# Order of the vector engine's quantisation steps in the FP4 feed-forward stage of an eight-stage block kernel

## What was changed

The generator gets one more point to stop at, behind the reciprocal of the scales. VectorE then runs an item as: product; maximum, scale, half scale and reciprocal of the gated values; the whole token quantisation of item n+1; three more steps of the gated values (normalise, exponent mask, add); the residual of item n-1; the remaining five steps. On GpSimd the signs of the gated values come first, then those of the tokens, then the copy of the item two ahead; before it was copy, tokens, gated values. No instruction that computes is added or removed. In the first item there is no residual, in the last no token quantisation.

```diff
--- before.py
+++ after.py
@@ -736,6 +736,7 @@
         nc.vector.tensor_scalar(self.half[:, :, :], self.scale[:, :, :], 0.5, None, ALU.mult).then_inc(sg[name + "_half"], 1)
         dve.wait_ge(sg[name + "_half"], n + 1)
         done(nc.vector.reciprocal(self.amax[:, :, :], self.half[:, :, :]))
+        yield
         dve.wait_ge(sg[name + "_mag"], n + 1)
         done(nc.vector.tensor_tensor(self.mag[:, :, :], self.mag[:, :, :], self.amax[:, :, :].to_broadcast(shape), ALU.mult))
         yield
@@ -843,11 +844,11 @@
                 qx.pool(pool, 0)
 
             def item(n, j, nxt=2):
+                qh.pool(pool, n)
+                if nxt:
+                    qx.pool(pool, n + 1)
                 if nxt == 2:
                     fixed(n + 2, j)
-                if nxt:
-                    qx.pool(pool, n + 1)
-                qh.pool(pool, n)
 
             run(pool, first, item)
 
@@ -981,19 +982,21 @@
         @block.vector
         def _(dve):
 
-            def quantize_tokens(n):
+            def tokens_quantized(n):
                 dve.wait_ge(sg["h_tok"], n + 1)
-                for _ in qx.dve(dve, n, h_tok[:, :, :], hq[:, :, :].rearrange(blocked, b=16), n):
-                    pass
+                return qx.dve(dve, n, h_tok[:, :, :], hq[:, :, :].rearrange(blocked, b=16), n)
 
             def hidden(n):
                 dve.wait_ge(sg["silu"], n + 1)
                 wait(dve, sg["qh_sign"], n)
                 nc.vector.tensor_tensor(hid[:, :, :], gate[:, :, :], ps_u[:, :, 0:I], ALU.mult).then_inc(sg["hid"], 1)
 
-            def quantize_hidden(n):
+            def hidden_quantized(n):
                 dve.wait_ge(sg["hid"], n + 1)
-                for _ in qh.dve(dve, n, hid[:, :, :].rearrange(blocked, b=16), hidq[:, :, :].rearrange(blocked, b=16), IT * n):
+                return qh.dve(dve, n, hid[:, :, :].rearrange(blocked, b=16), hidq[:, :, :].rearrange(blocked, b=16), IT * n)
+
+            def steps(of, count=None):
+                for _ in itertools.islice(of, count):
                     pass
 
             def residual(n):
@@ -1010,17 +1013,19 @@
                         next(weights, None)
 
                 ln.dve(dve, weight_step)
-                for _ in weights:
-                    pass
-                quantize_tokens(0)
+                steps(weights)
+                steps(tokens_quantized(0))
 
             def item(n, j, nxt=2):
                 hidden(n)
+                values = hidden_quantized(n)
+                steps(values, 2)
                 if nxt:
-                    quantize_tokens(n + 1)
+                    steps(tokens_quantized(n + 1))
+                steps(values, 3)
                 if not fresh(n):
                     residual(n - 1)
-                quantize_hidden(n)
+                steps(values)
 
             run(dve, first, item)
             residual(B - 1)
```

## What the kernel has to compute

```python
def fp4_quant_dequant(x):            # blocks of 16 along the last dim
    xb = x.reshape(shape[:-1] + (shape[-1] // BLOCK, BLOCK))
    scale = jnp.max(jnp.abs(xb), axis=-1, keepdims=True) / 6.0
    scale = jnp.maximum(scale, jnp.float32(1e-12))
    xn = xb / scale
    idx = jnp.searchsorted(_MID, jnp.abs(xn))
    q = _GRID[idx] * jnp.sign(xn) * scale
    return q.reshape(shape)
def fp4_linear(x, w):
    return jnp.einsum('bsk,nk->bsn', fp4_quant_dequant(x), fp4_quant_dequant(w))
gate = fp4_linear(x, w_gate)         # 128 -> 352
y = fp4_linear(x, w_up)
h = jax.nn.silu(gate) * y
return fp4_linear(h, w_down)         # 352 -> 128
...
h = _layernorm(x, axis=-1) * (1 + cb) + sb
x = x + gb * _L0_ffn_ref(h, L0_ffn_w_gate, L0_ffn_w_up, L0_ffn_w_down)
```

## Baseline

| what | value |
|---|---|
| time, median of 3 | 5469.85 us (5468.95 to 5472.7) |
| profiled execution, its own time | 5472.71 us |
| span of the profile | 5471.0 us |
| busy over the span | PE 90%, DVE 71%, ACT 61%, POOL 49% |
| the FP4 stage's loop of items, first to last product at L992 | 616.8 to 856.7 us, 16 products |
| 745 to 850 us (105 us of that stage), busy | DVE 91.01, PE 68.35, ACT 30.11, POOL 18.44 us |
| the granted TensorE clock there | 0.62 of full speed |
| SiLU of the gate (L952), in the period shown below | 721.32 to 722.08 us; the product that reads it starts at 727.59 us |
| GpSimd's product for the tokens' signs (L715) | 0.62 us |

### One profiled run, no edit

The page is one execution under the profiler, slowest core; times in us unless marked ns, Lnnn a source line. Parts: engine busy times, 40 slices in busy tenths (PEclk is TensorE's granted clock), DMA queues, the critical chain, the costliest instruction groups (busy, mean ns, idle before and its releaser), DMA issues. The chain is left out here.

```text
span 5471.0 us, 130377 instructions
## 1 busy us (share of the span) xinstructions
PE 4920.5 (90%) x50569; PEld 3357.5 (61%) x50569; DVE 3869.4 (71%) x6444; ACT 3359.2 (61%) x5923; POOL 2658.0 (49%) x1681
## 2 busy tenths in 40 slices
PE   7888566997999999999999999999999999799897
PEld 4444233664677667776777677767776777566543
DVE  5999786775777767776777777767776777477553
ACT  5776323554666666666666666666666666455444
POOL 4777110001566556665666566556665666266200
PEclk8999767998999999999999999999999999899898
DMA  2121000000000100010001000010001000000020
GB/s 84 62 77 62 4 0 7 2 2 26 12 11 11 31 14 11 11 31 11 11 11 31 14 11 11 19 27 11 11 12 31 12 11 11 14 2 2 24 62 20
DMA packets 76241, 113.89 MB, mean 21 GB/s; under 512 B 22496, under 2 KB 53424, under 8 KB 72048
## 3 DMA queue, kind: packets, MB, share of 16 engines
q1 hardware_dynamic: 67744, 110.60, 7.4%
q10 hardware_dynamic: 8256, 0.03, 0.1%
HBM read 70.38 MB, written 2.49 MB: 13 GB/s over the span
## 5 line engine op out<-in xcount | busy, mean ns | idle before, releaser
L2213 POOL TENSOR_TENSOR lt_qk<-lt_qk,lt_rot 128x1024 f32<-128x1024 f32 x384 | 906.7, 2361 | 203.1 <-DVE lt_rot L2577 203.1
L2223 POOL TENSOR_TENSOR lt_prob<-lt_prob,lt_total 128x1024 f32<-128x1024 f32 x192 | 365.1, 1902 | 1084.8 <-DVE lt_total L2599 1084.8
L2218 POOL TENSOR_TENSOR lt_qk<-lt_qk,lt_rnorm 128x1024 f32<-128x1024 f32 x384 | 726.3, 1902 | 109.7 <-ACT lt_rnorm L2453 102.1
L2260 PE MATMUL lt_ps<-lt_w_qk,lt_xs 128*128 128x512 f32 x1536 | 747.2, 610 | 21.3 <-DMA lt_scales<-in_L_scales 11.3
L2312 PE MATMUL lt_ps<-lt_z,lt_fold 128*128 128x256 f32 x3072 | 678.8, 379 | 1.6 <-ACT lt_z L2481 1.6
L2312 PEld LDWEIGHTS lt_ps<-lt_z,lt_fold 128*128 128x128 f32 x3072 | 584.6, 190 | 120.9 <-ACT lt_z L2481 24.7
L2574 DVE TENSOR_TENSOR lt_qk<-lt_ps,lt_table 128x1024 f32<-128x1024 f32 x384 | 468.7, 1221 | 73.9 <-ACT lt_sq L2443 67.0
L2577 DVE TENSOR_TENSOR lt_rot<-lt_ps,lt_table 128x512 f32<-128x512 f32 x768 | 491.3, 682 | 0.0
L2589 DVE TENSOR_REDUCE lt_nmax<-lt_ps 128x16 f32<-128x1024 f32 x192 | 229.5, 1195 | 359.8 <-PE lt_ps L2280 359.8
L2584 DVE TENSOR_REDUCE lt_norm<-lt_sq 128x16 f32<-128x1024 f32 x384 | 464.7, 1210 | 0.0
L2260 PEld LDWEIGHTS lt_ps<-lt_w_qk,lt_xs 128*128 128x128 f32 x1536 | 272.2, 192 | 251.0 <-issue 244.4
(11 more groups left out here) (409 smaller groups left out, 9881.3 us busy)
## 6 DMA issues: line engine op xcount, KB each, us to landing
mb_bs<-mb_rows SPq DMA_DIRECT2D x16, 1536.0 KB, 7.6
lt_xw<-lt_xw SPq DMA_DIRECT2D x192, 128.0 KB
mb_bs<-mb_rows SPq DMA_DIRECT2D x16, 512.0 KB, 4.3
mo_gate_b<-mo_rows SPq DMA_DIRECT2D x16, 512.0 KB, 5.6
lt_xs<-h SPq DMA_DIRECT2D x96, 64.0 KB, 1.9
lt_w_qk<-in_L_ffn_Wqkv SPq DMA_DIRECT2D x6, 1024.0 KB, 5.1
lt_xs<-h SPq DMA_DIRECT2D x96, 63.8 KB, 1.9
lt_wvT<-in_L_wvT SPq DMA_DIRECT2D x6, 512.0 KB, 7.4
```

What stands on the lines that cost most here:

```text
L2213: pool.tensor_tensor(qk[:, u, :, :], qk[:, u, :, :], rot[:, u % 2, :, :], ALU.add).then_inc(sg["added"], 1)
L2218: pool.tensor_tensor(qk[:, u, :, :], qk[:, u, :, :], rnorm[:, u, :, :].to_broadcast([P, H, DH]), ALU.mult).then_inc(sg["qk"], 1)
L2260: last = pe.matmul(AT[u][:, 512 * k:512 * k + 512], xs[:, m.j, c:c + P], w_qk[:, a, 512 * k:512 * k + 512], start=True, stop=True)
```

## Expected

VectorE was taken to bound the FP4 stage. 16.3 us of residual waits, less 3.5 for GpSimd, plus 4.0 in the last item, gave 16.8 us: 5469.85 becomes 5453 us, between 5446 and 5463.

## Timing with the edit

The edit hardly moved the run time (-0.16%).

The changed kernel takes 5462.72 us (median of 20 executions, 5451.37 to 5471.7), the kernel before, measured beside it, 5472.02 us (20 executions, 5462.8 to 5480.86). The ratio is 0.9984, 95% interval 0.9977 to 0.9991; taken from the ratio, the change saves about 8.8 us, between 4.9 and 12.6 (the medians differ by 9.3 us). Forecast were 16.8 us.

The account below looks back on a forecast made before the run.

Parts of the forecast that it names:

- a late gate: Product of each next item waiting for its gate; the forecast held the gate hidden, with some 2.5 us to spare.
- the first term: VectorE's wait ahead of the residual in the 14 items between: 16.3 us, 1.16 us each, all to go.
- The steady waits vanish: Ahead of the residual in 14 items: about 5 us of VectorE work fills the wait, so 16.3 us go.
- The next projection comes later, but the gate keeps 2.5 us to spare: Next item's up projection starts 1.8 us later; gate ready at 722.08 us for a product at 727.59 us, so hidden.
- GpSimd adds a short wait of 0.25 us an item, 3.5 us: At the tokens' last product VectorE waits briefly for GpSimd's signs: 0.25 us charged in 14 items, 3.5 us.
- The counter-argument against such a collision: GpSimd and VectorE stretching each other by 1.5 us an item would give about 5475 us; equal durations speak against it.
- The last item gains 4.0 us: Last item: three steps fill the 5.70 us residual wait, normalisation waits for the magnitudes; ends some 4 us earlier.
- the predicted 12.8: Gain in the steady items: 16.3 us of vanished residual waits less 3.5 us charged for GpSimd.
- the charge for GpSimd: Short VectorE wait for the tokens' signs from GpSimd: 0.25 us in 14 items, 3.5 us.

## Looking back

### Why the prediction was right in direction and wrong in size

**The main cause.** VectorE bounds this stage, and it stood 1.16 us in each of 14 items ahead of the residual, waiting for the down projection, and 5.70 us in the last item. The change puts other VectorE work there, and those waits are gone. This alone makes the kernel faster: with only the residual moved behind the third step of the gated values, and nothing else changed, the stretch from the first to the last product fell from 239.9 to 224.7 us, and the kernel took 14.8 us less (ratio 0.9973, 0.9961 to 0.9984). The whole change reached 232.6 us and 8.8 us less (ratio 0.9984, 0.9977 to 0.9991). The 7.9 us of the stretch between them are the second half of the answer: the whole change also puts the scales of the gated values ahead of the tokens. VectorE is then busy 4.6 us longer (209.8 and 214.4 us), the products wait 1.6 us for the gate where they did not wait, and the remaining 1.7 us are short gaps. The kernel times alone do not separate the two, as their intervals overlap; the 7.9 us rest on one traced execution of each. Three more kernels with the scales ahead of the tokens had stretches of 230.9 to 232.5 us, close to the whole change.

**Point by point.** The prediction's sum was 16.3 us of steady waits, less 3.5 us for GpSimd, plus 4.0 us in the last item, 16.8 in all. It put a late gate at nothing. Three of its steps failed: the first term was too large, the gate did not stay hidden, and what GpSimd costs is not a wait.

- *The steady waits vanish: half right.* They did, but 2.8 us of the 16.3 stayed, 0.23 us in each of the 12 items of the loop, and hardly any in the two that are written out (0.1 us together). In its new place the residual stands behind an instruction whose end VectorE waits for, and only then come the sequencer's register instructions for the item's index (12 of 0.099 us and 6 of 0.040 us at this line in the trace). With the scales ahead of the tokens and the residual directly behind them, the instruction in front is not waited for: the trace has the same 12 and 6 register instructions, and in the loop the engine never stands idle ahead of the residual. That they make the gap is inferred from this; no run took them away. The term was 13.5 us.
- *The next projection comes later, but the gate keeps 2.5 us to spare: wrong.* Products after the first waited 1.6 us for the gate. The slack that the prediction started from, 5.51 us between the end of SiLU and the product that reads it, is the longest of the 15 in the kernel before; they go from 1.8 to 5.5 us, 3.5 on average. One item earlier SiLU ends 2.92 us ahead of its product (708.37 and 711.29 us):

```profile
707.61 0.76 ACT L952 ACTIVATE fp_gate<-fp_ps_g 128x704 f32<-128x704 f32 x1 [5.15 <-PE fp_ps_u L890]
711.29 0.88 DVE L992 TENSOR_TENSOR fp_hid<-fp_gate,fp_ps_u 128x704 f32<-128x704 f32 x1
```

  The item that the slack was read from is one of two in the kernel before whose up projection ran nearly all at the upper clock. The first two rows below are the kernel before, from the turning of the tokens to the end of the up projection, in the item ahead of that one and in that one (0.50 is 1.2 GHz, 1.00 is 2.4 GHz); the other two are the changed kernel:

```profile
701.41:707.56 6.15, 5.69 (x12) 3.18 (x11) 5.50 (x9) 0.37 (x1) 2.39 (x2) 0.50 0.00 0
717.64:721.29 3.65, 3.19 (x13) 1.96 (x11) 3.03 (x6) 0.37 (x1) 1.31 (x1) 0.95 0.00 0
...
637.11:643.32 6.21, 5.75 (x11) 3.21 (x12) 5.97 (x9) 0.37 (x1) 0.00 (x0) 0.50 0.00 0
652.96:658.43 5.47, 5.01 (x12) 2.92 (x12) 5.01 (x8) 0.37 (x1) 0.00 (x0) 0.58 0.00 0
```

  The granted clock over these stretches was 0.50 to 0.64 in 13 of 15 items of the kernel before and in all 15 of the changed one. From the end of the tokens to the gate it took 7.0 us on average before and 6.6 after, so TensorE's part did not become slower. What moved the gate are the tokens: they end 8.6 us behind the product instead of 5.5. The scales in front of them are 1.8 us of that, as forecast; about 1.1 us are the token steps, which GpSimd now holds up by 1.4 us in an item instead of 0.3; 0.2 us are gaps. With 3.1 us off, 0.4 back from TensorE and items 0.5 us shorter, the 3.5 us of slack become 0.3 on average.

  The low clock still has a part in the waits that are left. TensorE stood still 2.6 to 4.4 us ahead of each steady projection of the changed kernel. With eight extra matmuls in that pause the granted clock was 0.96 or more in 14 of the 15 items, there the gate came 4.7 us behind the tokens on average, and no product waited for it; the one projection that still ran at 0.50 fed the second product, which waited 0.9 us. The stretch shrank by 1.7 us to 230.9, not all of it through the gate. A low clock alone makes no wait: with only the residual moved a projection also ran at 0.50, but its tokens came early and no product waited.
- *GpSimd adds a short wait of 0.25 us an item, 3.5 us: near in size by luck, wrong in mechanism.* VectorE did not wait for the signs. Its own instructions were held up while GpSimd's products ran: in one item the tokens' add (at 648.93 us) starts 0.31 us behind the start of GpSimd's product, takes 1.49 us instead of 0.42, and ends 0.29 us behind that product's end. Over the stretch VectorE's busy time rose only from 211.1 to 214.4 us, 3.2 us net, because a collision of the same size was there before, in the gated values' normalisation (1.78 us). With GpSimd's products cut to one block, the normalisation of the kernel before fell to 0.92 us, the add of the changed kernel to 0.48 us, and the two stretches to 225.2 and 214.1 us. VectorE's busy time fell by 18.0 and 18.2 us: the collisions with the products moved, and did not grow. The 3 us net stay with the products cut, mostly in the tokens' rounding mask, which now runs beside GpSimd's copy.

  The Trainium skill, "SBUF — State Buffer", section "Who interferes with whom", says that a VectorE instruction with two SBUF inputs contends with a GpSimd instruction that reads SBUF. It says of VectorE's two-port modes that whoever issues first has the shared ports for the whole instruction, and that the other blocks. The trace agrees: 1.49 us against 0.42, and an end just behind the product's. It also says that issue order, not the shape of an operation, decides who blocks. The trace agrees here too: the tokens' exponent mask, which started 0.02 us ahead of GpSimd's product in the same item (648.60 and 648.62 us), took 0.29 us; in a later item it started 0.09 us behind it and took 1.45:

```profile
835.53 1.38 POOL L715 TENSOR_TENSOR fp_qh_sign<-fp_qh_sign,fp_qh_half 128x704 f32<-128x704 f32 x1 [12.55 <-ACT fp_qh_sign L709]
835.62 1.45 DVE L744 TENSOR_SCALAR fp_qx_level<-fp_qx_mag 128x256 int32<-128x256 int32 x1
```

- *The counter-argument against such a collision was wrong.* The prediction held that the equal durations of these operations in all items speak against GpSimd and VectorE stretching each other by 1.5 us in an item. They were equal because they collided in every item in the same way. The stretching was there, 1.4 us in an item, but 1.2 us of it had been paid before the change, in the two normalisations. The row to compare with was the last product of the same item, 704 elements of two SBUF inputs in 0.89 us, against the normalisation's 1.78.
- *The last item gains 4.0 us: right, with 4.8 measured.* The stretch from the last product to the next stage fell from 23.9 to 19.1 us. The three steps fill the wait there and the normalisation waits for the magnitudes (0.67 us), as forecast. It also took 0.89 us instead of 1.78, while the mask behind it was held up to 1.59.

**The account of the stretch.** Residual's wait 13.5 us less (16.3 less 2.8), VectorE's busy time 3.2 more, the gate 1.6 more; these give 8.7 less, and 7.3 were measured. The 1.4 us between are short gaps of VectorE. The largest is ahead of the tokens' maximum, 1.6 us over the 15 items where there was none before. Of the 5.5 us by which the steady items fell short of the predicted 12.8, 2.8 lie in the floor of the residual's wait, 1.6 in the gate and 1.4 in these gaps; the charge for GpSimd was 0.3 too high.

The stage's 12.1 us and the kernel's 8.8 us (4.9 to 12.6) agree within the interval; whether the other stages give anything back is not settled.

### What to carry to other kernels

A wait that other work could fill needs the smallest reorder that fills it. Either of the two moves removed this wait; adding the one that puts work ahead of a chain feeding TensorE cost 7.9 us of the stage, so changes that come together should be timed apart. A slack that a reorder will use up is to be read over all items: here one item showed 5.5 us where the average was 3.5 and the least 1.8. Before an order of VectorE's work is changed beside GpSimd products, an instruction that takes twice as long as its like of the same size is a collision already there: ask where it goes, and what stands behind it.

### What the runs showed of the hardware

- A VectorE instruction is delayed nearly to the end of a GpSimd product that started ahead of it, and the profile counts the delay as its own busy time: 1.49 us instead of 0.42 for the tokens' add, with no wait listed. This also holds for one with a single SBUF input: the integer mask (L744, 128x256) took 1.38 us on average with GpSimd's old order in the changed kernel, against 0.29 us alone. Such masks run faster than the two-input steps, 0.29 and 0.53 us for 256 and 704 elements against 0.42 and 0.89.
- GpSimd's work is stretched too where VectorE is first: its copy of 128x256, started 0.97 us behind the normalisation of the gated values in the kernel before, took 1.06 us; it took 0.51 us on average in the changed kernel, and 0.39 us there with GpSimd's products cut.
- Matmuls whose result nobody reads, placed in TensorE's pause, kept the granted clock up: the projection behind them ran at 1.00 in one item (652.40 to 656.30 us), where the changed kernel had 0.50 to 0.64 in its items. The stage was 1.5 us shorter (251.7 to 250.2, one execution), though TensorE's busy time in the distances rose from 132.9 to 156.0 us.
